# A second wait in GpSimd's gather loop: half groups two ahead of VectorE's products instead of four ahead of its messages

## The diff under test

Before a gather of tile j = 0 or j = 2 of half group hg, from half group 2 on, GpSimd also waits until the products of the same pair of tiles of half group hg - 2 are done. The older wait, on the messages of half group hg - 4, stays.

```diff
                         if hg >= 4:
                             pool.wait_ge(e_msg, hg - 3)
                         for j in range(HALF):
                             tile = hg * HALF + j
+                            if hg >= 2 and j % 2 == 0:
+                                pool.wait_ge(e_free, 2 * (hg - 2) + j // 2 + 1)
                             pool.indirect_dma_start(
                                 out=sender[:, hg % 4, j, :], out_offset=None, in_=t["table"],
```

## The computation

```python
s = s @ W_up_s * inv;  v = einsum('nui,uw->nwi', v, W_up_v) * inv      # table of nodes
h = silu(edge_feats @ A1 + b1);  h = silu(h @ A2 + b2);  tpw = h @ A3
w0, w1, w2, w3 = split(tpw, 4, axis=1)
ss, vs = s[sender], v[sender]                                          # gather by edge
out_s0 = ss * y_s * w0
out_s3 = einsum('eui,ei->eu', vs, y_v) / R3 * w3
out_v1 = ss[:, :, None] * y_v[:, None, :] * w1[:, :, None]
out_v2 = vs * y_s[:, :, None] * w2[:, :, None]
message = segment_sum(concat([out_s0, out_s3, out_v1, out_v2]), receiver) / 10.0
```

## The kernel as it stood

| what | value |
| --- | --- |
| time, median of 3 runs (lowest to highest) | 2174.83 us (2173.65 to 2175.36) |
| the profiled execution's own time | 2172.47 us |
| its span in the trace | 2170.9 us |
| busy: PE, DVE, ACT, POOL | 1901.1, 1579.9, 1515.4, 1587.6 us |
| edge gathers (line 862) | 832, 944 ns each, 785.4 us in all; 280.3 us idle before them, 278.3 us of it "issue" |
| first edge gather starts | 1110.91 us |
| the chain that ended last | POOL 32%, issue 11%, PE 3%, ACT 2%, DVE 1% of the span |

### Its profile

The page is one execution under the profiler, slowest core; times in us unless marked ns, Lnnn a source line. Parts: engine busy times, 40 slices in busy tenths (PEclk is TensorE's granted clock), DMA queues, the critical chain, the costliest instruction groups (busy, mean ns, idle before and its releaser), DMA issues.

```text
span 2170.9 us, 32629 instructions
## 1 busy us (share of the span) xinstructions
PE 1901.1 (88%) x10173; PEld 1482.4 (68%) x10173; DVE 1579.9 (73%) x3607; ACT 1515.4 (70%) x4706; POOL 1587.6 (73%) x1673
## 2 busy tenths in 40 slices
PE   7799999999999999999879888888888888888886
PEld 5688877778887877777746666555556555556554
DVE  5789777777777777777757676676666676777666
ACT  5666666656666666666549887777778777787875
POOL 6677777777777777777537777777777777777774
PEclk9999999999999999999969999999999999999998
DMA  8677777777777777777432222222222222223222
GB/s 292 221 232 224 238 242 228 210 211 211 210 211 211 210 210 212 210 211 211 122 91 58 56 56 58 59 53 59 58 54 58 59 53 59 58 54 97 54 53 55
DMA packets 118698, 299.97 MB, mean 138 GB/s; under 512 B 29058, under 2 KB 42604, under 8 KB 118524
## 3 DMA queue, kind: packets, MB, share of 16 engines
q0 software_dynamic: 90912, 263.36, 42.4%
q1 hardware_dynamic: 27612, 34.51, 4.7%
HBM read 278.50 MB, written 19.26 MB: 137 GB/s over the span
## 4 chain that ended last, share of the span: by engine, by line
POOL 32%; issue 11%; PE 3%; ACT 2%; DVE 1%; DMA 1%; POOLq 0%; SPq 0%; DVEq 0%; ACTq 0%
POOL sender L862 32%; ACT bank L984 1%; PE bank L928 1%; PE bank L896 1%; PE bank L884 0%; PE bank L877 0%; DMA sender<-table,src_index 0%; DVE y_high L1072 0%; DMA feats<-attr_in 0%; DVE side L1029 0%; DVE msg L1032 0%; DVE msg L1040 0%; ACT h L964 0%; PE bank L907 0%; DVE msg L1030 0%
## 5 line engine op out<-in xcount | busy, mean ns | idle before, releaser
L862 POOL DMA_INDIRECT sender<-table,src_index x832 | 785.4, 944 | 280.3 <-issue 278.3
L318 POOL DMA_INDIRECT shared<-gates,seq_index x784 | 743.2, 948 | 244.2 <-issue 236.4
L984 ACT ACTIVATE bank<-bank,attr 128x64 f32<-128x64 f32 x3328 | 699.6, 337 | 179.7 <-DVE msg L1032 177.3
L562 ACT ACTIVATE bank<-bank,bias 128x512 f32<-128x512 f32 (+1 forms) x624 | 393.3, 633 | 326.6 <-PE bank L396 314.9
L386 PE MATMUL bank<-ident,shared 128*128 128x128 f32 x3136 | 417.6, 275 | 49.1 <-DMA shared<-gates,seq_index 33.1
L386 PEld LDWEIGHTS bank<-ident,shared 128*128 128x128 f32 x3136 | 360.2, 141 | 127.9 <-DMA shared<-gates,seq_index 71.5
L928 PE MATMUL bank<-msg,select 128*128 128x256 f32 x1664 | 437.3, 400 | 5.3 <-DVE msg L1040 5.3
L896 PEld LDWEIGHTS bank<-a,h 64*128 64x128 f32 x1664 | 205.3, 191 | 335.6 <-issue 181.5
L896 PE MATMUL bank<-a,h 64*128 64x128 f32 x1664 | 242.9, 287 | 163.6 <-ACT bank L984 162.3
L1029 DVE TENSOR_TENSOR side<-sender,bank 128x192 f32<-128x192 f32 x416 | 145.8, 351 | 321.4 <-DMA sender<-table,src_index 278.7
L396 PE MATMUL bank<-h_hi,w_lo 128*128 128x512 f32 (+1 forms) x832 | 352.8, 424 | 2.2 <-DVE w_lo L612 2.2
(11 more groups left out here) (119 smaller groups left out, 2149.3 us busy)
## 6 DMA issues: line engine op xcount, KB each, us to landing
sender<-table,src_index POOLq DMA_INDIRECT x832
gates<-shared SPq DMA_DIRECT2D x49, 256.0 KB, 3.6
shared<-gates,seq_index POOLq DMA_INDIRECT x784, 3.7
feats<-attr_in SPq DMA_DIRECT2D x13, 256.0 KB, 2.7
x<-x_t_in SPq DMA_DIRECT2D x12, 256.0 KB, 4.0
table<-up SPq DMA_DIRECT2D x12, 256.0 KB, 2.3
out<-shared SPq DMA_DIRECT2D x9, 256.0 KB
shared<-x_t_in SPq DMA_DIRECT2D x3, 704.0 KB, 9.8
```

The source lines that it names most:

```text
L318: pool.indirect_dma_start(out=rows[:, k % SLOTS, j, :], out_offset=None, in_=t["gates"], in_offset=bass.IndirectOffsetOnAxis(ap=seq_index[ ...
L562: act_e.activation(candidate[:, k % 2, 0:width] if gate == 2 else values, values, ACT.Tanh if gate == 2 else ACT.Sigmoid, bias=bias2[:, ga ...
L862: pool.indirect_dma_start(out=sender[:, hg % 4, j, :], out_offset=None, in_=t["table"], in_offset=bass.IndirectOffsetOnAxis(ap=src_index[: ...
L984: last = act_e.activation(wy[:, j, :, k, :], w[:, 2 * i + j, :, min(k, 1), :], ACT.Copy, scale=attr[:, k, tile:tile + 1])
```

## A guess before measuring

The prediction took GpSimd's issuing of gathers, one each 1.25 us, to bound the edge stage. It summed 2174.8 + 7.9 (start) + 0.5 (late products) = 2183.2 us, range 2180 to 2190 us.

## On the chip

The edit hardly moved the run time (+0.38%).

| | before | after |
| --- | --- | --- |
| median, fast runs | 2174.3 us (9 runs) | 2182.53 us (9 runs, 2179.73 to 2185.25) |
| ratio | | 1.0038, 95% interval 1.0027 to 1.0048 |
| span of the profiled execution | 2170.9 us | 2180.1 us |
| edge gathers: busy, idle before them | 785.4, 280.3 us | 785.4, 288.3 us |
| first edge gather starts; last one starts | 1110.91; 2149.30 us | 1112.12; 2158.5 us |

The kernel is slower, by 8.2 us (the interval gives 5.9 to 10.4 us). Of the 9.2 us between the two spans 1.2 us arise before the edge stage, where the two programs are the same. Within the stage the stretch from first to last gather grew from 1038.4 to 1046.4 us, and GpSimd's idle time there grew by the same 8.0 us; its busy time did not move.

What follows compares the result with a forecast made beforehand.

Steps and rivals of the forecast that it cites:

- GpSimd's issue bounds the stage: Edge stage: GpSimd issues one gather each 1.25 us almost throughout; a gather not issued at the start is never made up.
- The size, 7.9 us: Start of the edge stage: tile 8 waits for the first pair's products until 1129.6 us, making tile 16 7.9 us later.
- No further wait at the start: After tile 16, ScalarE's pace gives each later pair in time, so no further wait was found there.
- In the middle there is slack, and the waits are free: Middle of the edge stage: products end 2.75 us before tile 316, which waits for them; new waits counted as free.
- The 0.5 us for late products in the middle: Middle of the edge stage: 0.5 us added for products later than the slack; the longest ScalarE wait could cost about 1 us.
- The rival that each wait costs GpSimd 20 ns: Edge stage, far side: each of some 412 new waits costs GpSimd 20 ns, giving 2191 us; no separate chance given.
- The other rival, that the first pairs begin earlier or the lost lead is partly won back while ScalarE sets the pace: Stage start: VectorE and ScalarE begin earlier, or lost lead costs only few microseconds; time stays 2176 us; no separate chance.

## Afterwards

### Why the prediction was right

The main cause of the loss is a single wait at the start of the edge stage. Before, GpSimd had started 15 gathers when the first products ended; after, it stops behind the eighth, before tile 8, for 8.93 us instead of 0.30. Less the 0.77 us that a later gather no longer waits, and with 0.13 us at another, that is 8.0 of the 8.2 us by which the runs differ. A kernel with this one wait alone has 8.1 us more idle time before its gathers than the kernel before, and one with the 376 waits from half group 20 on alone has none more. GpSimd's issue of gathers, one each 1.25 us without a pause, sets the length of the rest of the stage, so a gather not issued at the start is missing at the end.

- **"GpSimd's issue bounds the stage": right.** After tile 20 no gather waited longer than the usual 0.30 us gap, and with a wait before tile 4 alone, 5.0 us more than before tile 8 alone were expected and 4.8 us more of idle time measured (266.9 against 262.1 us). A loss at the start is handed on in full.
- **The size, 7.9 us: right.** The sum over the trace is 8.0 us, the runs' difference 8.2 us. The prediction counted tiles in the old trace, found the one that the new wait holds and the products that release it, and took the 0.27 us from release to start that it read at tile 16; it set tile 8 at 1129.6 us, and less the 1.2 us by which this stage began later it started at 1129.5. It also took off what the old wait had cost tile 16 (0.77 us). With only that one wait in place the ratio was 1.0036 (1.0021 to 1.0052), and the idle time 8.1 us more.
- **"No further wait at the start": nearly right.** One more gather, tile 20, starts 0.13 us late. Its products ended at 1145.11 us, in time by the 0.27 us that the prediction used for a release; but where the older wait stands ahead of the new one, as it does from half group 4 on, a release took 0.75 us.
- **"In the middle there is slack, and the waits are free": right.** With the waits from half group 20 on alone, 376 of the 412, the ratio was 0.9998 (0.9988 to 1.0008). The 2.75 us between products and gather, read at one place, is near the median of 2.73 us but not a constant: the least after the change is 0.77 us. It is not all slack either, since a release takes 0.75 us; about 2.0 us are. That it is no more than a few microseconds was shown by moving the waits one half group nearer: 2756.6 us, 581 us over before.
- **The 0.5 us for late products in the middle: not needed in this execution.** The prediction drew it from a wait of VectorE for ScalarE of 3.7 us before. After the change the longest such wait between 1250 and 2050 us is 0.4 us, and no gather was held. The trace before does have two places near 1980 us where the products ended only 0.18 and 0.52 us ahead of a gather, less than the 0.75 us of a release; the worse one came from rows that landed 5.1 us after their gather's start and not from ScalarE. By these rows, as an estimate, the new wait could cost some 0.6 us in such an execution, so the size was not unreasonable, and whether it shows depends on how late single landings are. Without the term the sum would have been 2182.7 us, and 2182.53 us were measured; with runs from 2179.73 to 2185.25 us the closeness of either sum is luck too.
- **The rival that each wait costs GpSimd 20 ns: wrong.** The program did grow by 204 instructions, one for each of the 204 half groups whose first gather has the older wait too; with the late waits alone it grew by 188, for 188 half groups. The Trainium skill, "Perfetto Trace Analysis", section "Identifying Dependency Chains", says that instructions that wait on several engines may have extra semaphore instructions put ahead of them. Here both waits are on VectorE, a case that the page does not name, and the counts grow by one for each pair of waits. While the releases come early they cost no time: the gap stays at 0.30 us.
- **The other rival, that the first pairs begin earlier or the lost lead is partly won back while ScalarE sets the pace: wrong.** The first products began 17.4 us after the first gather in both traces (17.45 and 17.40). From 1110 to 1190 us VectorE's waits for ScalarE did fall, from 30.8 us in 24 times to 24.1 us in 10, but it waited for gathered rows instead, 12.0 us in 8 times against 0.9 us in one. Nothing of the 8.0 us was won back.

### What to carry to other kernels

When, as here, an engine issues without a pause to the end of a stage, a limit on how far it may run ahead costs what it holds back at the start, once, and nothing in the middle while the release comes in time; the size is read from the old trace by finding the first issue that the new limit holds. The middle has a cliff: two half groups ahead was free, one ahead cost about 3 us in each half group, since a landing (2.51 us), a pair of products (0.95 us) and the release (0.75 us) no longer fit into the 1.25 us between two gathers. To see whether a named wait is real, look at its longest time against the usual gap, not at its sum, nor at the engine's share of the chain: 194 gathers were put down to VectorE's products after the change, and one of them was delayed. The name can fail the other way too: the 0.13 us by which tile 20 was held stand under "issue".

### What the runs showed of the hardware that had not been expected

- A held gather starts 0.26 to 0.27 us after the end of the products that release it where the new wait stands alone (tile 8), but 0.75 us after it where the older wait stands ahead of it: tile 20 after the change (1145.11 to 1145.86 us), and 0.75 us in the median of 188 half groups with the products one half group ahead. Where the older wait stands alone it is 0.27 us too (tile 16 before). The program has one instruction more for each such pair of waits, which fits; that the extra 0.48 us comes from it was not tested by a run of its own.
- From the start of a gather's issue to VectorE's use of the rows 2.5 to 2.7 us pass as a rule; 1.6 us of it lie behind the end of the 0.94 us of issue. About one in ten takes longer: 3.3 us at 1497.46 us after the change, 5.1 us at 1974.60 us before it. The Trainium skill, "DMA: Bandwidth & Descriptors", section "Anatomy of one DMA — SWDGE (gpsimd) path", gives about 2.0 us fixed plus bytes over 436 GB/s; for the 64 KB here that is an estimate of 2.15 us. The page counts dispatch and the making of descriptors in, so the figure beside it is the 2.54 us from the start of the issue, 0.4 us more; from the end of the issue it is 1.6 us.
- With GpSimd held one half group ahead, TensorE's granted clock was 0.81 of its higher level of 2.4 GHz on average from 1400 to 2400 us, where the kernel after the change had 0.98 from 1400 to 2100 us; TensorE was busy for 68% of the first stretch and 83% of the second. The time went by GpSimd's waits all the same: their 571 us and the seven gaps' 12 us cover the 581 us.
